# A graph-network kernel: new order of VectorE's passes and empty turns in the dense stage, row factors at once, scatter unchecked

### What is the reference?

```python
h = relu(layernorm(x))
xl, xr, e = h @ W_l + b_l, h @ W_r + b_r, edge_attr @ W_e
logits = einsum(leaky_relu(xl[src] + xr[dst] + e), att)   # 4 heads of 16
alpha = segment_softmax(logits, dst)
o = segment_sum(xl[src] * alpha, dst) + bias
o = batchnorm(o) * gamma + beta
x1 = x + gelu(o + h)
h = relu(layernorm(x1))
deg = segment_sum(1, dst) + 1; dis = deg ** -0.5
out = x1 + segment_sum((h @ W)[row] * dis[row] * dis[col], col) + b   # edges and self loops
```

### Which lines change?

VectorE's turn gets another order: passes that read two operands from SBUF alternate with passes that read one (the other being in PSUM or absent). The reciprocals and shifts of the rows of x are made for two chunks and then for all 47 others, not chunk by chunk. Three empty turns stand ahead of the last chunk, whose `agg` term is added after the matmuls. The scatter has no bounds check; rows that were dropped go to spare rows of a larger `agg`. The first loads of `agg` are issued earlier, the opening matmuls of z too, and the tables of the last stage are loaded over two queues.

```diff
+BUBBLE = 3
@@ edge tables
-                dve.tensor_scalar(skips, is_end[:, :], -SKIP, SKIP, ALU.mult, ALU.add)
+                dve.tensor_tensor(skips, dst_i[:, :], spare_row, ALU.subtract)
...
-                dve.tensor_tensor(row_i[:, :], dst_i[:, :], skips, ALU.add)
+                dve.tensor_tensor(skips, skips, is_end[:, :], ALU.mult)
+                dve.drain()
+                dve.tensor_tensor(row_i[:, :], skips, spare_row, ALU.add)
@@ scatter
-                        rec[:, a, 0:ROW], None, bounds_check=last_row, oob_is_err=False).then_inc(stored[j % 2], 16)
+                        rec[:, a, 0:ROW], None, bounds_check=None).then_inc(stored[j % 2], 16)
@@ dense stage
+        LAST = CHUNKS - 1
+        slots = list(range(LAST)) + [None] * BUBBLE + [LAST]
+        def each(slot, *stages):
+            if chunk_in(slot) is not None:
+                for stage in stages:
+                    stage(chunk_in(slot))
@@ SyncE
-                load_agg(0)
-                for j in range(CHUNKS + 7):
-                    if j + 1 < CHUNKS:
-                        if j + 1 >= EARLY:
-                            load_x(j + 1)
-                        load_agg(j + 1)
-                    if 0 <= j - 3 < CHUNKS:
-                        store_x1(j - 3)
-                    if 0 <= j - 6 < CHUNKS:
-                        store_v(j - 6)
+                load_x(EARLY)
+                for j in range(len(slots) + 7):
+                    each(j - 3, store_x1)
+                    each(j - 6, store_v)
+                    if EARLY < j + 2 < CHUNKS:
+                        load_x(j + 2)
+                    if j + 1 >= EARLY:
+                        each(j + 1, load_agg)
@@ TensorE
                 def z_sum(m):
-                    pe.wait_ge(agg_in_z, m + 1)
+                    if m < LAST:
+                        pe.wait_ge(agg_in_z, m + 1)
+                    else:
+                        pe.wait_ge(x1_made, m - 1)
...
-                for j in range(CHUNKS + 5):
-                    if 0 <= j - 3 < CHUNKS:
-                        turn(j - 3)
-                    if 0 <= j - 1 < CHUNKS:
-                        z_sum(j - 1)
-                    if 0 <= j - 4 < CHUNKS:
-                        weigh(j - 4)
+                for j in range(len(slots) + 5):
+                    each(j - 3, turn)
+                    each(j - 1, z_sum)
+                    each(j - 4, weigh)
@@ VectorE
-                def scale_shift(m):
-                    scale, at = nw_of(NW_SCALE, m), slice(m * ROWS, (m + 1) * ROWS)
-                    dve.reciprocal(scale, norm_x[:, 0, at])
...
+                def factors(a, b):
+                    at = slice(a * ROWS, b * ROWS)
+                    dve.reciprocal(norm_x[:, 0, at], norm_x[:, 0, at])
...
                 dve.wait_ge(root_x, 1)
+                factors(0, EARLY)
                 for m in range(EARLY):
-                    scale_shift(m)
+                    dve_rows(m)
+                    dve_rows_scaled(m)
+                factors(EARLY, CHUNKS)
...
+                def centre(m):
                     dve.reduce_sum(nw_of(NW_SUM, m), t3(xd_of(m), D), AX_X)
...
-                for j in range(CHUNKS + 6):
-                    if EARLY <= j < CHUNKS:
-                        scale_shift(j)
-                    if 0 <= j - 1 < CHUNKS:
-                        add_sums(j - 1)
-                    if j - 4 in root_after:
-                        scale_out(j - 4)
-                    if 0 <= j - 5 < CHUNKS:
-                        make_v(j - 5)
-                    if 0 <= j - 3 < CHUNKS:
-                        variance(j - 3)
-                    if 0 <= j - 2 < CHUNKS:
-                        make_x1(j - 2)
+                for j in range(len(slots) + 6):
+                    if chunk_in(j - 4) in root_after:
+                        scale_out(chunk_in(j - 4))
+                    each(j - 5, make_v)
+                    if EARLY <= j < CHUNKS:
+                        dve_rows(j)
+                    each(j - 3, variance)
+                    if EARLY <= j < CHUNKS:
+                        dve_rows_scaled(j)
+                    each(j - 2, make_x1)
+                    each(j - 1, add_sums)
+                    each(j - 2, centre)
```

More of the change, by code:

```diff
@@ L83 @@
 BIG = 1.0e30
-SKIP = float(1 << 20)
 LN_EPS = 1e-5
@@ L147, in build @@
         blocks_needed = sb("blocks_needed", [1, CHUNKS], I32)
-        last_node = sb("last_node", [1, 1], I32)
         att_b = sb("att_b", [P, D])
@@ L172, in build @@
         sums_tmp = sb("sums_tmp", [P, 7, ROWS])
-        nw = sb("nw", [P, 7, S_RING, ROWS])
+        nw = sb("nw", [P, 5, S_RING, ROWS])
         vecs = sb("vecs", [1, 3, D])
@@ L199, in build @@
         skips = work[:, 3 * ALLT:4 * ALLT]
+        spare_row = work[:, 6 * ALLT:7 * ALLT].bitcast(I32)
         block_in = work[0:1, 4 * ALLT:4 * ALLT + CHUNKS * BLOCKS].rearrange("p (m k) -> p m k", k=BLOCKS)
@@ L267, in _ @@
                 pool.memset(chunk_first[:, 0:1], N - CHUNK).then_inc(chunks_known, 1)
-                pool.iota(last_node[:, :], pattern=[[0, 1]], base=N - 1, channel_multiplier=0).then_inc(chunks_known, 1)
+                pool.iota(spare_row, pattern=[[1, ALLT]], base=NT, channel_multiplier=ALLT).then_inc(chunks_known, 1)
                 pool.iota(row_n, pattern=[[1, ET]], base=0, channel_multiplier=0).then_inc(chunks_known, 1)
@@ L277, in _ @@
                 pool.wait_ge(ident_zero, 2)
-                pool.wait_ge(chunks_known, 8)
             @block.vector
@@ L425, in finished @@
                 pool.sem_inc(stored_blocks, 1)
-            last_row = pool.value_load(last_node[0:1, 0:1], min_val=0, max_val=N - 1)
             for j in range(BLOCKS):
@@ L476, in build @@
         ps_turn, ps_v = ps[:, 2048:3072], ps[:, 3072:4096]
-        NW_DIS, NW_SUM, NW_VAR, NW_STD, NW_SCALE, NW_SHIFT, NW_OUT = range(7)
+        NW_DIS, NW_SUM, NW_VAR, NW_STD, NW_OUT = range(5)
         root_after = [m for m in range(CHUNKS) if m % 2 or m == CHUNKS - 1]
@@ L485, in nw_pair, with chunk_in @@
             return nw[:, what, a - m % 2:a + 1, :]
+        LAST = CHUNKS - 1
+        slots = list(range(LAST)) + [None] * BUBBLE + [LAST]
+        def chunk_in(slot):
+            return slots[slot] if 0 <= slot < len(slots) else None
+        def each(slot, *stages):
+            if chunk_in(slot) is not None:
+                for stage in stages:
+                    stage(chunk_in(slot))
         def hd_of(m):
@@ L522, in load_x, with load_agg @@
                         sp.wait_ge(x1_stored[m % X_RING], 16 * (m // X_RING))
+                        sp.wait_ge(centred, m - X_RING + 1)
                     sp.dma_start(xd_of(m), chunk_at(x, D, m)).then_inc(xd_in[m % X_RING], 16)
+                def load_agg(m):
+                    if m >= 2:
+                        sp.wait_ge(agg_taken, m - 1)
+                    sp.wait_ge(o_blocks, sp.value_load(blocks_needed[0:1, m:m + 1], min_val=1, max_val=BLOCKS))
+                    sp.dma_start(ad[m % 2], chunk_at(agg, ROW, m)).then_inc(ad_in[m % 2], 16)
                 for j, v in enumerate((bias, gamma, beta)):
@@ L529, in _ @@
                     load_x(m)
+                for m in range(EARLY):
+                    load_agg(m)
                 sp.wait_ge(edges_done, 1)
@@ L537, in _ @@
                 sp.wait_ge(pads_stored, 48)
[L539 to L543, removed]
                 def store_x1(m):
@@ L674, in rows @@
                 def rows(m):
-                    act.wait_ge(x_scaled, m + 1)
+                    if m in (0, EARLY):
+                        act.wait_ge(x_scaled, 1 if m < EARLY else 2)
                     act.wait_ge(xd_in[m % X_RING], 16 * (m // X_RING + 1))
@@ L681, in rows @@
                         last = act.activation(hd_of(m)[:, at], xd_of(m)[:, at], ACT.Relu,
-                                              bias=nw_of(NW_SHIFT, m)[:, r:r + 1], scale=nw_of(NW_SCALE, m)[:, r:r + 1])
+                                              bias=norm_x[:, 1, m * ROWS + r:m * ROWS + r + 1],
+                                              scale=norm_x[:, 0, m * ROWS + r:m * ROWS + r + 1])
                     last.then_inc(h_made, 1)
@@ L695, in gelu @@
                 def gelu(m):
-                    act.wait_ge(z_made, m + 1)
+                    act.wait_ge(z_made if m < LAST else agg_in_z, m + 1)
                     act.activation(z[m % 2], z[m % 2], ACT.Gelu).then_inc(gelu_made, 1)
+                    if m == LAST:
+                        act.activation(pen[:, 0, 0:1], eps[:, :], ACT.Sqrt)
                 def square(m):
@@ L709, in relu_turned @@
                     act.activation(rT[m % 2], ps_turn, ACT.Relu).then_inc(rT_made, 1)
-                for j in range(CHUNKS + 5):
-                    if j - 4 in root_after:
-                        root(j - 4)
-                    if 0 <= j - 2 < CHUNKS:
-                        gelu(j - 2)
-                    if 0 <= j - 3 < CHUNKS:
-                        square(j - 3)
```

(77 more changed lines are left out.)

### What does the profiler show before the change?

How to read it: one execution, slowest core, us unless ns; L and a number is a source line. 1 busy time by engine, 2 the same in 40 slices (tenths; PEclk the granted TensorE clock), 3 DMA queues, 4 the chain that set the end, 5 groups by cost and what they waited for, 6 DMA issues and landing times. The chain is left out here.

```text
span 2173.8 us, 32985 instructions
## 1 busy us (share of the span) xinstructions
PE 1370.2 (63%) x7045; PEld 1081.4 (50%) x7047; DVE 1550.4 (71%) x4551; ACT 1066.2 (49%) x2756; POOL 1568.7 (72%) x1593
## 2 busy tenths in 40 slices
PE   1331624526163442616288888888659999999998
PEld 0220523315152331405144555455449999999998
DVE  5447667586776858676759999999666766776776
ACT  1341635435163543626258888888614544443331
POOL 5777777777777777777777777777737777777740
PEclk9775866758586775858578888888775555555555
DMA  6531423224132322312157787777558888887740
GB/s 95 93 98 26 121 66 101 83 58 127 26 113 73 108 78 67 90 36 59 34 159 230 235 250 238 231 238 234 179 133 188 195 188 189 192 189 176 155 109 20
DMA packets 445804, 287.00 MB, mean 132 GB/s; under 512 B 363297, under 2 KB 394383, under 8 KB 445681
## 3 DMA queue, kind: packets, MB, share of 16 engines
q1 hardware_dynamic: 388455, 237.18, 39.5%
q0 software_dynamic: 50496, 48.42, 9.8%
q10 hardware_dynamic: 6730, 0.21, 0.8%
HBM read 172.85 MB, written 116.72 MB: 133 GB/s over the span
## 5 line engine op out<-in xcount | busy, mean ns | idle before, releaser
L590 POOL DMA_INDIRECT work<-in_x,idx_stage x784 | 770.0, 982 | 249.8 <-issue 235.2
L1362 PE MATMUL ps<-rec,work 128*128 x2368 | 520.8, 422 | 31.4 <-issue 19.9
L1362 PEld LDWEIGHTS ps<-rec,work 128*128 128x128 f32 x2368 | 510.3, 332 | 42.1 <-issue 41.2
L431 POOL DMA_INDIRECT agg<-rec,row_i x392 | 416.0, 1061 | 122.2 <-issue 118.5
L1289 POOL DMA_INDIRECT rec<-vt,edge_tab x392 | 370.6, 946 | 120.9 <-issue 115.7
L743 PE MATMUL ps<-ident,work 128*128 128x128 f32 x392 | 81.3, 370 | 424.5 <-ACT work L631 424.2
L631 ACT ACTIVATE work<-work,small 128x64 f32<-128x64 f32 x784 | 265.8, 426 | 115.8 <-DVE small L859 115.8
L743 PEld LDWEIGHTS ps<-ident,work 128*128 128x128 f32 x392 | 62.4, 190 | 436.1 <-ACT work L631 436.1
L1312 ACT ACTIVATE ps<-ps,rec 128x64 f32<-128x64 f32 x784 | 168.9, 303 | 124.0 <-PE ps L1362 122.2
L1393 DVE TENSOR_TENSOR work<-ps,norm_x 128x1024 f32<-128x1024 f32 x152 | 185.6, 1221 | 37.2 <-PE ps L1362 28.6
L1404 DVE TENSOR_TENSOR work<-ps,work x152 | 105.1, 691 | 124.0 <-ACT ps L1312 107.4
(11 more groups left out here) (221 smaller groups left out, 2147.3 us busy)
## 6 DMA issues: line engine op xcount, KB each, us to landing
work<-in_x SPq DMA_DIRECT2D x98, 512.0 KB, 4.0
agg<-work SPq DMA_DIRECT2D x49, 520.0 KB
work<-agg SPq DMA_DIRECT2D x49, 520.0 KB, 4.3
x1t<-work SPq DMA_DIRECT2D x49, 512.0 KB, 5.2
vt<-work SPq DMA_DIRECT2D x49, 512.0 KB
work<-vt SPq DMA_DIRECT2D x98, 256.0 KB
work<-x1t SPq DMA_DIRECT2D x98, 256.0 KB
out_x<-work SPq DMA_DIRECT2D x97, 256.0 KB, 2.9
```

The source lines that it names most:

```text
L431: pool.indirect_dma_start(agg, bass.IndirectOffsetOnAxis(ap=row_i[:, a:a + 1].bitcast(U32), axis=0), rec[:, a, 0:ROW], None, bounds_check= ...
L590: pool.indirect_dma_start(xg[s][:, a:a + D], None, x, bass.IndirectOffsetOnAxis(ap=idx_stage[s][:, i:i + 1].bitcast(U32), axis=0), bounds_ ...
L1362: last = pe.matmul(acc[:, bass.ds(to[k], D)], onehot[:, r * OH + k * P:r * OH + (k + 1) * P], msgs[:, bass.ds(of[k], D)], start=False, sto ...
```

### What were the times without the change?

| what | before |
|---|---|
| median of three runs (lowest to highest) | 2179.66 us (2172.57 to 2179.66) |
| profiled execution: its time, its span | 2175.59 us, 2173.8 us |
| mean granted TensorE clock | 0.686 |
| VectorE busy in the span | 1550.4 us, 71% |
| GpSimd busy in the span | 1568.7 us, 72% |
| 1300 to 1340 us (dense stage): PE, VectorE, ScalarE, GpSimd busy | 33.92, 36.69, 33.06, 30.86 us of 40 |
| the same stretch: granted clock, share of the DMA engines | 0.85, 0.79 |
| L431, the scatter's instructions, 392 | 416.0 us busy, 1061 ns each, 122.2 us idle before them |

### What did the forecast say?

VectorE was taken to set the dense stage's pace, stalling on weigh: 48 x (12.5 - 9.6) = 139 us more, less 14, 5 and 5 us, stated as about +113 on 2179.7, so 2290 us, range 2240 to 2335.

### Faster or slower?

Change in run time: +12.7%.

The changed kernel takes 2452.84 us (median of four runs, 2449.83 to 2458.69) against 2177.64 us for the kernel before in the same comparison: ratio 1.1271, 95% interval 1.124 to 1.1302, 275 us more. The profiled execution took 2458.69 us, with a span of 2456.9 us.

What follows compares the result with a forecast made beforehand.

Steps and rivals of the forecast that it cites:

- VectorE would stall in each turn: Dense stage: with add_sums at the turn's end, VectorE waits 3 to 4.5 us per turn at make_v for weigh.
- The path from the start of add_sums to weigh's end: Dense-stage loop: 7.0 and 8.6 us, read from two turns before the change; gives a turn of 11.9 to 13.5 us.
- the forecast turn of 12.5: Dense stage: likely length of VectorE's turn after the change, within 11.9 to 13.5 us, against 9.6 us before.
- From make_v to the next add_sums, 4.9 us: Rest of VectorE's loop: three wide passes (3.7 us), two narrow ones (1.0) and a small one (0.2), 4.9 us.
- Sum: 48 x 2.9 us = 139 us more: Dense stage: 48 turns, each growing from 9.6 to 12.5 us, cost 139 us; after savings about +113 us.
- some 24 us off: Savings: some 14 us of the wait at the end, 5 us at the dense stage's start, 5 us behind it.
- The scatter stops being a limit: End of dense stage: the scatter, whose last block VectorE awaited for 14.0 us, no longer limits the kernel.
- The way to the other side: Dense stage: TensorE has weigh ready despite its order, VectorE's turn is 9.0 us, kernel about 2135 us; faster: chance 0.09.

### Why the prediction had the direction and the cause, and less than half of the size

The main cause of the measured 275 us is the place of one VectorE pass in the dense stage. `add_sums`, which writes a chunk's `agg` term into z, moved from the front of VectorE's turn to its end. TensorE kept the order z_sum (the matmuls that complete z, and wait for that pass) and only then weigh (the product with W2), and `make_v`, early in VectorE's next turn, waits for weigh. With `add_sums` put back to the front, and all else of the change kept, the kernel took 2147.2 us against 2452.8. The new order put alone into the kernel before took 2507.1 us.

- **VectorE would stall in each turn, by 3 to 4.5 us, on the loop add_sums, z_sum, weigh, make_v.** The loop is right, the stall was longer: VectorE waited for weigh in 47 turns, 321.4 us in all or 6.8 us each, against 6.1 us in all before, and each step of the loop started as the one before it ended.
- **The path from the start of add_sums to weigh's end takes 7.0 to 8.6 us, so the turn becomes 11.9 to 13.5 us, likely 12.5.** This is the step that failed. The path to make_v, 7.6 us in the forecast turn of 12.5, took 11.2 us on the mean (11.86 in the turn looked at), and the mean turn was 15.9 us. The forecast took the durations in the loop as they were in two turns of the kernel before, in which TensorE had idled only 1.7 and 1.0 us ahead of z_sum and then ran at its higher clock for all or part of the path. In the new loop it stands idle for 5.3 us there, the granted clock falls to 0.50, and each pair of z_sum matmuls takes 3.78 us, where it had taken 1.98 in the faster turns. With that idle time filled by repeated transpositions the first pair took 1.98 us again, the mean path 8.7 us, and the kernel 2342 us: 2.5 of the 3.6 us that the forecast lacked in the path, and 110 us of the kernel's time, are the clock after long idle time. The other 1.1 us come largely from taking two turns for all: in the kernel before the path was 8.4 us on the mean and up to 10.3 us. Why part of it runs at the lower clock even after 0.97 us of idle time is open.
- **From make_v to the next add_sums, 4.9 us.** Right: 4.75 us.
- **Sum: 48 x 2.9 us = 139 us more, some 24 us off, about +113.** These terms give 115 and not 113 us. From the first add_sums to the 48th the kernel took 294 us more and not 139. The 24 us were too much: the first add_sums came 8 us sooner (5 forecast), the way from the 48th to the last make_v, with the last chunk's wait, was 1.4 us shorter (14 forecast), and what follows it 0.9 us (5 forecast), so 11 us came off. The rest of the change, measured with add_sums alone put back, saved 28 us, nearly all in the turns (47 of them took 418.7 us against 445.5).
- **The scatter stops being a limit.** Right in the changed kernel: its last scatter instruction starts at 1546.2 us, while the last chunk's turn comes at 1868. With add_sums put back it is the limit: the last chunk waits 17.5 us for its `agg`, and the scatter without its bounds check is hardly faster (1055 ns an instruction against 1061).
- **The way to the other side, TensorE having weigh ready, 2135 us.** The order forbade it; with add_sums at the front it came to 2147 us.

A fix on TensorE's side alone is not enough. With weigh ahead of z_sum the kernel took 2320.8 us, since the next loop (add_sums, z_sum, gelu, square, variance, make_x1) then held VectorE for 193.7 us in 48 turns.

### What carries over to other kernels?

When a pass moves within an engine's turn, follow what the other engines have behind the step that waits for it, each in its own list of steps: the loop's length is the sum along these lists, not the work of one engine. Where the new order makes TensorE wait, size its matmuls by rows that followed a like idle time, at the lower level of the clock, and not by rows of the busy kernel; and read a path in many turns, as here two turns showed 7.0 and 8.6 us of one that went up to 10.3. All else of the change was worth 28 us here, and the broken overlap cost 306 us.

### What did the runs show of the hardware?

TensorE's granted clock was 1.00 over the transpositions at the end of a turn's work in the changed kernel, 0.50 over the 7.3 us of z_sum matmuls after 5.3 us of idle time, and 0.60 over weigh; more work, put into that idle time, made the kernel 110 us faster. Yet idle time is not all: with the transpositions done six times over, the clock was 0.53 for 3.3 us amid nearly unbroken work. With add_sums put back to the front of the turn TensorE worked for 11 us on end at 0.55, after 2.4 us of idle time, and in the last stage of the changed kernel it was busy for 37.0 of 40 us at 0.50. The rows are of these two kernels (start:end, us; busy us of PE, PEld, DVE, ACT, POOL; granted clock, DMA share, GB/s); the first has 7 us at the higher level at its end:

```profile
1302.00:1320.00 18.00, 17.90 (x64) 10.40 (x64) 15.93 (x19) 15.91 (x31) 14.04 (x14) 0.73 0.78 248
```

```profile
1940.00:1980.00 40.00, 37.02 (x169) 36.10 (x169) 26.35 (x32) 20.09 (x78) 30.24 (x33) 0.50 0.85 190
```

The Trainium skill, "TensorE: Matmul & The Clock Gate", section "What's actually happening", says that activity releases the clock; the gain from filling the idle time agrees with it. The lower clock amid unbroken work is not explained by idle time between matmuls, and its cause is open.
